# Norms by half, and the setup of the weights as steps of the plan beside graph 0's norm

## The edit

The layer norm's mean and variance, reciprocal root and shift are steps of half a layer (4 tiles), and each half's tiles wait for their own half alone. The weights' products are steps of the common plan, each with its PSUM bank, and the steps that read them wait for them. The loads are split in two sets: W, a_12, a_1 and a_2 of layer 0 first on ScalarE's queue, all others behind; on SyncE's queue x and two parts of graph 0's adjacency matrix come ahead of the weights. The raw weights lie in the buffers of the GRU's gates and of slot 1's query parts, not in slot 1's adjacency buffer, so graph 1's load of the adjacency matrix no longer waits for the products. Value products and weighted sums go in groups of 2 tiles, not 3. The planner's costs, latencies and start times are changed too.

```diff
+        loads_a = [(raw["W0"][:], p0["W"]), (raw["a_12"][:], p0["a_12"]), (raw["a_1"][:], p0["a_1"]), (raw["a_2"][:], p0["a_2"])]
+        loads_b = [
+            (w_vals[:, 0, 0:D], p0["W_2"]), (w0_1[:], p0["W_1"]), (raw["W2"][:], p2["W"]), (raw["W3"][:], p3["W_w"]),
+            (w_vals[:, 1, 0:D], p2["W"]), (raw["W_b"][:], column(p3["W_b"])), (bias3[:, 0:D], everywhere(p3["W_b"], D)),
+            (raw["ai_w"][:], p3["ai_w"].rearrange("o p -> p o")), (raw["aj_w"][:], p3["aj_w"].rearrange("o p -> p o")),
+            (raw["aib"][:], everywhere(p3["ai_b"], 1)), (raw["ajb"][:], everywhere(p3["aj_b"], 1)),
...
-        GROUPS = [range(3 * g, min(3 * g + 3, T)) for g in range((T + 2) // 3)]
+            loads_b += [(b_ih[:, g:g + 1], column(p1["b_ih"][g * D:(g + 1) * D])), (b_hh[:, g:g + 1], column(p1["b_hh"][g * D:(g + 1) * D]))]
+
+        GROUPS = [range(t, t + 2) for t in range(0, T, 2)]
...
-            "stats": {"DVE": 0.85}, "mean_var": {"DVE": 0.65}, "rstd": {"POOL": 1.95}, "shift": {"DVE": 0.17},
...
-            "gate": {"PE": 1.05}, "gate_out": {"ACT": 0.69}, "r_n": {"DVE": 0.7}, "n_sum": {"DVE": 0.7}, "n": {"ACT": 0.72},
...
+            "stats": {"DVE": 0.8}, "mean_var": {"DVE": 0.33}, "rstd": {"POOL": 2.0}, "shift": {"DVE": 0.2},
...
+            "gate": {"PE": 1.4}, "gate_out": {"ACT": 0.64}, "r_n": {"DVE": 0.65}, "n_sum": {"DVE": 0.61}, "n": {"ACT": 0.68},
...
-        LATENCY = {"PE": 0.25, "ACT": 0.08, "DVE": 0.08, "POOL": 0.1, "SP": 0.1}
+        LATENCY = {"PE": 0.25, "ACT": 0.15, "DVE": 0.15, "POOL": 0.15, "SP": 0.1}
...
-                step("mean_var", k, L, after=[("stats", k, L, h) for h in range(H)])
-                step("rstd", k, L, after=[("mean_var", k, L)])
-                step("shift", k, L, after=[("rstd", k, L)])
-                for t in range(0, T, 2):
-                    step("h_nat", k, L, t, after=[("shift", k, L)] + [before("store", kp, h) for h in range(H) if L == "att0"])
+                    step("mean_var", k, L, h, after=[("stats", k, L, h)])
+                    step("rstd", k, L, h, after=[("mean_var", k, L, h)])
+                    step("shift", k, L, h, after=[("rstd", k, L, h)])
+                    for t in range(h * TH, (h + 1) * TH, 2):
+                        step("h_nat", k, L, t, after=[("shift", k, L, h)] + ([before("store", kp, h)] if L == "att0" else []))
...
+            def product(*name, after=()):
+                step("setup", *name, after=list(after), takes=("bank", ("setup", *name), 1), until=[("setup_out", *name)])
+                step("setup_out", *name, after=[("setup", *name)])
+
+            step("setup_out", "bias", after=[])
+            product("W0T")
+            product("a12W", after=[("setup_out", "W0T")])
+            product("g0", after=[("setup_out", "a12W")])
+            product("v0", after=[("setup_out", "W0T")])
+            product("W3")
+            product("W2T")
+            product("v23", after=[("setup_out", "W2T"), ("setup_out", "bias")])
+            for g in range(3):
+                product("w_hh", g)
+                product("w_ih", g)
+            for l in range(GRU_LAYERS):
+                product("weight", l)
+                product("wg_in", l, after=[("setup_out", "weight", l)] + [("setup_out", "w_ih", g) for g in range(3)])
+
+        list_setup_steps()
         for k in range(GRAPHS):
             list_steps(k)
+        LANDED = {("setup", "W0T"): 5.5, ("load_adj", 0, 0): 2.5, ("load_adj", 0, 2): 8.0}
+        LANDED |= {name: 13.0 for name in needs if name[0].startswith("setup") and name[1] in ("bias", "W3", "W2T", "w_hh", "w_ih", "weight")}
+        EARLY = [("load_x", 0, h) for h in range(H)] + [("load_adj", 0, c) for c in range(2)]
 
...
-            rank = {name: ahead[name] + (HEAD_START if name[1] % 2 == 0 else 0.0) for name in needs}
-
-            free = {"PE": 27.0, "DVE": 27.0, "ACT": 10.0, "POOL": 3.0, "SP": 4.0}
+            rank = {name: ahead[name] + (HEAD_START if name[0].startswith("setup") or name[1] % 2 == 0 else 0.0) for name in needs}
+
+            free = {"PE": 3.0, "DVE": 1.0, "ACT": 9.0, "POOL": 3.0, "SP": 0.7}
...
-                        at = max([space, free[e]] + [end[n] + (LATENCY[engine_of[n]] if engine_of[n] != e else 0.04) for n in needs[name]])
+                        at = max([space, free[e], LANDED.get(name, 0.0)] + [end[n] + (LATENCY[engine_of[n]] if engine_of[n] != e else 0.04) for n in needs[name]])
...
             pe.wait_ge(*ident_ready.at("ident"))
-            pe.wait_ge(loaded_w, 16 * N_LOADS)
...
+                name = (what,) if i is None else (what, i)
+                if what == "W0T":
+                    pe.wait_ge(loaded_a, 16 * len(loads_a))
+                elif what in ("W3", "W2T", "w_hh", "w_ih", "weight"):
+                    pe.wait_ge(loaded_b, 16 * len(loads_b))
+                take("setup", *name)
+                to = bank_of("setup", *name)
+                if what in ("W0T", "W3", "W2T"):
...
             def do_vals(k, L, g):
+                if k < 2 and g == 0:
+                    pe.wait_ge(loaded_b, 16 * len(loads_b))
+                    for what in (("v0",) if L == "att0" else ("v23", "W3")):
+                        pe.wait_ge(*made("setup_out", what))
...
+            for dst, src in loads_a:
+                act.dma_start(dst, src).then_inc(loaded_a, 16)
+            for dst, src in loads_b[0::2]:
+                act.dma_start(dst, src).then_inc(loaded_b, 16)
+
...
             def q_hi(k, h):
                 act.wait_ge(*made("q", k, h))
+                if k < 2:
+                    act.wait_ge(*made("setup_out", "v0"))
+                    act.wait_ge(*made("setup_out", "v23"))
...
+            def setup_out(what, i=None):
+                name = (what,) if i is None else (what, i)
+                if what == "bias":
+                    dve.wait_ge(loaded_b, 16 * len(loads_b))
...
+                def split(hi, lo, src):
+                    dve.tensor_copy(hi, src).then_inc(*dve_s.done("split", *name))
+                    dve.wait_ge(*dve_s.last())
+                    return dve.tensor_tensor(lo, src, hi.bitcast(F32), ALU.subtract)
+
+                if what in ("W0T", "W2T"):
+                    m = dve.tensor_copy(raw[what][:], got[:, 0:P])
+                if what == "W3":
+                    m = dve.tensor_copy(w_vals[:, 2, 0:D], got[:, 0:P])
...
+            def do_mean_var(k, L, h):
+                dve.wait_ge(*made("stats", k, L, h))
+                for t in range(h * TH, (h + 1) * TH):
                     m = dve.bn_aggr(mean_var[k][:, t, :], stats[k][:, t, :])
-                m.then_inc(*signal("mean_var", k, L))
-
-            def do_shift(k, L):
-                dve.wait_ge(*made("rstd", k, L))
-                dve.scalar_tensor_tensor(shift[k][:], mean_var[k][:, :, 0], -1.0, rstd[k][:], ALU.mult, ALU.mult).then_inc(*signal("shift", k, L))
+                m.then_inc(*signal("mean_var", k, L, h))
+
+            def do_shift(k, L, h):
+                dve.wait_ge(*made("rstd", k, L, h))
+                dve.scalar_tensor_tensor(tiles_of(shift[k], h), mean_var[k][:, h * TH:(h + 1) * TH, 0], -1.0, tiles_of(rstd[k], h),
+                                         ALU.mult, ALU.mult).then_inc(*signal("shift", k, L, h))
 
             def h_nat_pair(k, L, t0):
...
-                if k == 1 and c == 0:
-                    sp.wait_ge(*weights.at("all"))
...
-            early = [("load_x", 0, h) for h in range(H)]
-            for what, *at in early:
+            for what, *at in EARLY:
                 do[what](*at)
-            for dst, src in loads[0::2]:
-                sp.dma_start(dst, src).then_inc(loaded_w, 16)
+            for dst, src in loads_b[1::2]:
+                sp.dma_start(dst, src).then_inc(loaded_b, 16)
```

More of the change, by code:

```diff
@@ L72, in build @@
         scores = sb("scores", [P, SCORES, N])
-        gru_hn = [sb(f"gru_hn{k}", [P, N]) for k in SLOTS] * PAIRS
+        gru_hn_at = (nc.sbuf_base + 31) // 32 * 32
+        sb("gru_hn_place", [P, 2 * N + 8])
+        gru_hn = [nc.alloc_sbuf_tensor_at(f"gru_hn{k}", [P, N], F32, offset=gru_hn_at + 4 * N * k) for k in SLOTS] * PAIRS
         turned = sb("turned", [P, 2, N])
@@ L476, in _ @@
             pe.wait_ge(*ident_ready.at("ident"))
-            pe.wait_ge(loaded_w, 16 * N_LOADS)
[L479 to L491, removed]
-            pe.wait_ge(*weights.at("copies2"))
-            for l in range(GRU_LAYERS):
-                pe.matmul(bank(l)[:, 0:3 * D], raw["weightT"][:, l, :], raw["w_ihT"][:], start=True, stop=True).then_inc(*setup_pe.done("wg_in", l))
-            pe.matmul(bank(3)[:, 0:P], raw["a_12"][:], raw["W0T"][:], start=True, stop=True).then_inc(*setup_pe.done("a12W"))
-            pe.matmul(bank(4)[:, 1:2], raw["W0T"][:], raw["a_2"][:], start=True, stop=True)
-            pe.matmul(bank(4)[:, 2:3], raw["W0T"][:], raw["a_1"][:], start=True, stop=True)
-            pe.matmul(bank(4)[:, 3:4], raw["W2T"][:], raw["a2"][:, 0:1], start=True, stop=True)
```

(124 more changed lines are left out.)

148 lines of the change are left out of this document (55 added, 93 removed).

## The program it belongs to

```python
h = jnp.maximum(_layernorm(x, axis=-1), 0.0)
x = x + _L0_gnn_ref(h, adj, ...)   # softmax(where(adj>0, leaky(Ax' + Ay + h W a_12 (h W)'), NEG)) @ h @ W_2 + h @ W_1, elu
h = jnp.maximum(_layernorm(x, axis=-1), 0.0)
x = x + _L1_gnn_ref(h, adj, ...)   # 3 times: m = h @ weight[i]; aggr = A' @ m; h = gru_cell(aggr, h, w_ih, w_hh, b_ih, b_hh)
h = jnp.maximum(_layernorm(x, axis=-1), 0.0)
x = x + _L2_gnn_ref(h, adj, ...)   # Wh = h @ W; softmax(where(adj>0, (Wh@a1) + (Wh@a2)', NEG)) @ Wh, elu
h = jnp.maximum(_layernorm(x, axis=-1), 0.0)
x = x + _L3_gnn_ref(h, adj, ...)   # Wh = h @ W_w' + W_b; softmax(where(adj>0, leaky(Wh@ai' + (Wh@aj')'), NEG)) @ Wh, elu
```

## Baseline

| | before |
|---|---|
| median of 3 runs | 1357.48 us (1356.47 to 1357.85) |
| the profiled execution, its span | 1354.85 us, 1353.1 us |
| mean granted TensorE clock | 0.957 of full speed |
| PE busy | 1196.3 us, 88% of the span |
| VectorE (DVE) busy | 1021.2 us, 75% |
| ScalarE (ACT) busy | 792.3 us, 59% |
| GpSimd (POOL) busy | 318.7 us, 24% |
| adjacency load of 1 MB, issue to landing | 9.1 us, median of 32 |
| x load of 256 KB, issue to landing | 2.9 us, median of 16 |

### Its profile

One profiled execution on the slowest core, in us unless ns is written; L12 is line 12 of the kernel. 1 busy time (PEld: TensorE's weight loads), 2 busy tenths in 40 slices (PEclk: granted clock), 3 DMA queues, 4 the chain that ended last, 5 costly groups with the idle time before them and its releaser, 6 DMA issues. The chain is left out here.

```text
span 1353.1 us, 22489 instructions
## 1 busy us (share of the span) xinstructions
PE 1196.3 (88%) x7732; PEld 1053.3 (78%) x7732; DVE 1021.2 (75%) x2583; ACT 792.3 (59%) x1104; POOL 318.7 (24%) x148
## 2 busy tenths in 40 slices
PE   2899989898998979999999888999999897978677
PEld 1788877787778869988778777998778797956467
DVE  4985677877678899777678799876777798654666
ACT  0666565574456767775456667765456677733346
POOL 5920012601011188000110189200110072001000
PEclk9899989998999989999999898999999998989788
DMA  8100300100320010000203010000030000000000
GB/s 270 43 1 1 125 1 1 32 1 1 124 97 29 1 32 16 17 1 1 95 30 126 1 32 16 18 1 1 6 120 1 1 9 25 17 0 1 1 1 16
DMA packets 30222, 44.51 MB, mean 33 GB/s; under 512 B 3360, under 2 KB 21920, under 8 KB 30112
## 3 DMA queue, kind: packets, MB, share of 16 engines
q1 hardware_dynamic: 27984, 42.54, 8.8%
q10 hardware_dynamic: 2128, 0.53, 0.2%
HBM read 38.87 MB, written 4.19 MB: 32 GB/s over the span
## 5 line engine op out<-in xcount | busy, mean ns | idle before, releaser
L599 PE MATMUL psum<-vals,turned 128*128 128x129 f32 x3072 | 407.2, 278 | 8.0 <-DVE turned L897 6.0
L599 PEld LDWEIGHTS psum<-vals,turned 128*128 128x128 f32 x3072 | 380.3, 194 | 17.4 <-DVE turned L897 7.9
L588 PE MATMUL psum<-ident,scores 128*128 128x128 f32 x1536 | 234.3, 286 | 58.3 <-ACT scores L701 51.9
L879 DVE CUSTOM_DVE_ANT_0 scores<-psum,mask 128x1024 f32<-128x1024 f32 x192 | 233.7, 1219 | 40.4 <-PE psum L588 18.6
L588 PEld LDWEIGHTS psum<-ident,scores 128*128 128x128 f32 x1536 | 190.8, 148 | 70.9 <-ACT scores L701 46.5
L701 ACT ACTIVATE scores<-scores,shift_by 128x1024 f32<-128x1024 f32 x192 | 216.5, 1143 | 32.9 <-DVE shift_by L889 25.8
L707 ACT ACTIVATE turned<-psum 128x512 f32<-128x512 f32 x248 | 144.7, 593 | 105.1 <-PE psum L588 103.7
L694 ACT ACTIVATE scores<-scores,s_col 128x1024 f32<-128x1024 f32 x128 | 146.2, 1146 | 66.7 <-DVE vals L865 31.7
L999 POOL TENSOR_SCALAR rstd<-mean_var 128x8 f32<-128x8 f32 x32 | 7.3, 228 | 666.0 <-DVE mean_var L812 624.7
L616 PE MATMUL psum<-edges,part_hi 128*128 128x512 f32 x384 | 154.6, 403 | 0.3 <-ACT extra L673 0.3
L616 PE MATMUL psum<-edges,part_lo 128*128 128x512 f32 x384 | 152.1, 396 | 0.0
(11 more groups left out here) (140 smaller groups left out, 2049.6 us busy)
## 6 DMA issues: line engine op xcount, KB each, us to landing
adj_in<-in_adj SPq DMA_DIRECT2D x32, 1024.0 KB, 9.1
xs<-in_x SPq DMA_DIRECT2D x16, 256.0 KB, 2.9
out_x<-h_nat SPq DMA_DIRECT2D x16, 256.0 KB, 2.8
raw_w_ih<-in_L_gnn_w_ih ACTq DMA_DIRECT2D x1, 192.0 KB, 4.5
raw_w_hh<-in_L_gnn_w_hh SPq DMA_DIRECT2D x1, 192.0 KB, 4.7
raw_weight<-in_L_gnn_weight SPq DMA_DIRECT2D x1, 192.0 KB, 5.0
raw_W<-in_L_gnn_W ACTq DMA_DIRECT2D x1, 64.0 KB, 2.9
raw_a<-in_L_gnn_a ACTq DMA_DIRECT2D x1, 64.0 KB, 3.3
```

The source lines that it names most:

```text
L588: m = pe.transpose(tile_of(to, i), tile_of(scores_of(k, L, t), h * TH + i), ident[:])
L599: m = pe.matmul(acc(k, L, t), tile_of(turned_of(k, L, t), i), vals[k][:, i, :], start=t % 3 == 0 and i == 0, stop=i == T - 1, skip_group_c ...
L879: dve.tensor_tensor_reduce(scores_of(k, L, t), logit.rearrange("p b n -> p (b n)"), mask[k][:, t, :], 1.0, LOWEST, ALU.add, ALU.max, top[k ...
```

## Forecast, written ahead of the run

The prediction took PE as busiest in the middle (1049 of 1140 us) and VectorE as pacing the start. 1357.5 - 14 (start) - 2 (end) - 3 (middle) gave 1338.5 us, range 1325 to 1349.

## On the chip

The edit saved 2.6% of the run time.

| | before | after |
|---|---|---|
| median | 1356.97 us (4 runs) | 1321.72 us (1320.29 to 1322.93, 4 runs) |
| ratio of after to before | | 0.974, 95% interval 0.9723 to 0.9756 |
| span of the profiled execution | 1353.1 us | 1320.8 us |

A forecast was written before the change was run, and what follows sets the result against it.

The forecast's parts named there:

- The start: Setup and graph 0's first stage: statistics start once x lands, giving VectorE about 10 us, filled holes 3 to 5: 14 us.
- VectorE as the pace of graph 0's first stage: Graph 0's first stage: VectorE, busy 14.75 of 15 us from 45 to 60 us, sets the time, not PE.
- The weights: Weight loads at the start: sharing the DMA with the first adjacency loads, they land 1 to 2 us later.
- The end: End of the run, where no other graph fills in: norms by halves shorten the chain, 1 to 2 us; 2 in the sum.
- The middle: Middle of the run: halves and the plan's new costs take 3 us from PE's 91 us of holes.
- 20 us of holes to the bad: Middle, strongest way to slower: the new plan's order raises PE's holes from 91 to 111 us, 1361 us; slower had chance 0.04.
- its 5: Gain forecast outside the start: 2 us at the end and 3 us in the middle.

## Afterwards

### Why the prediction was wrong

**The main cause.** The kernel took 1321.7 us for 1357.0. It gained those 35.3 us because the start moved forward, and more because the plan, made anew for norms by halves, groups of two and new costs, leaves PE fewer holes (the time in which PE multiplies nothing) while the two graphs fall into step and at the tail. The start is 8 to 9 us. The other 26 to 27 us come with the new plan and its pieces. The halves are needed for most of them: with a half's tiles again waiting for both halves the changed kernel took 1343.2 us, and 1360.0 with its plan otherwise kept. With groups of three it took 1334.4 us, in one draw of the plan, and there PE's holes did not grow. The new costs alone on the old kernel took 1355.7 us against 1355.8. With the old costs the changed kernel took 1361.5 us and, in a second draw, 1341.4; but in both of these runs ScalarE made none of the 64 value copies, 40 of which it made in the changed kernel, so they don't tell what the costs are worth. The losses by whole norm and groups of three, 21.5 and 12.7 us, add up to more than the 26 to 27 us, so the gain cannot be split into shares of the parts. Two smaller parts of the change were never undone: a half's tiles of a new graph wait for the store of their own half alone, and the loads of graph 1's adjacency matrix no longer wait for the products of weights (issued from 16.09 us, before from 25.36).

**The start, forecast at 14 us, gave 8 to 9 us.** VectorE starts on the norm at 4.25 us instead of 25.36, and by 80 us PE was 8.3 us of work ahead. With the setup put back in front, the plan kept, the kernel was 14.9 us slower, which looks like the forecast; but that run's norm started at 31.22 us, 5.9 us later than before the change, and without those it is about 9 us, an estimate. The forecast took VectorE as the pace of graph 0's first stage, and the trace agrees: it is busy 7.00 of the 7 us from 28 to 35, while PE, 21 us sooner at its first transpose, got its first score tile only 4.6 us sooner. A detail was missed: part of that is the plan's doing, which put later weights' products ahead of logits whose last operand was ready 13 us earlier.

**The weights, forecast 1 to 2 us later, landed 3.8 us later.** VectorE's copy that needs the last one started at 17.82 instead of 14.04 us, with 2 MB of adjacency loads ahead on SyncE's queue. The forecast put the delay down to shared bandwidth. The issues were late as well: that of the last weight load ended at 13.30 us instead of 8.08. A transfer on ScalarE's queue slowed too: w_ih took 7.6 us to land instead of 4.5. The Trainium skill, in "DMA: Bandwidth & Descriptors", section "Issuing engines are not separate DMA queues", says that DMAs started from different engines run on the same 16 DMA engines and interleave; this trace agrees, as the adjacency loads were SyncE's, though w_ih also stands later on its own queue now.

**The end, forecast at 2 us, held within a microsecond by windows.** PE's holes in the last 104 us fell from 32.5 to 29.7 us, and its idle time ahead of the last norm's transposes from 7.49 to 5.50 us. From the last even graph's store on the holes fell by 5.1 us.

**The middle, forecast at 3 us, is the step that failed.** The forecast took 3 us out of PE's 91 us of holes between 110 us and 104 us from the end, for the halves and the new costs together. Those holes fell by 19.5 us: 6.2 us from 110 us to the last store of graph 0, 8.0 us from there to the last store of graph 2, 3.0 us from there to that of graph 6, and 2.3 us behind it. So 3 us is what the steady part gave, where another graph fills the gaps, and even there the time fell by only 1 us, from 620 to 619 us. The mis-sized part is the ramp, in which graph 2 starts beside a half-done graph 1: from the store of graph 0 to that of graph 2 the kernel took 281 us before and 260 after, and that gain stays to the end. Two kinds of waits fell in the middle: PE's waits for softmax tiles from 41.5 us (longest 8.6) to 15.4 (longest 1.5), and those for normalised tiles from 14.1 to 6.5 us. A third rose, that for the GRU's new state, from 10.3 to 21.9 us. The forecast allowed a new plan 20 us of holes to the bad and, with the halves, 3 us to the good; nearly 20 us came on the good side.

Taken as a sum, the start came out 5 to 6 us below its 14 and the rest 21 to 22 us above its 5, so two terms missed in opposite ways.

What stays open is what the costs are worth in the changed kernel. Besides the value copies, the old table prices a half's mean and variance at 0.65 us, which is what the whole took (8 tiles in 0.62 us), so the planner sees more VectorE work than there is. No run changed one of these alone. Open too is why PE's busy time is 7 to 13 us longer, for the same 7732 matmuls, in the runs with the whole norm, the old costs or groups of three than in the changed kernel.

### What to carry to other kernels

When a planner places the work at build time, smaller pieces and a table of costs that fits them come as one change: here the costs alone brought nothing, and the pieces with a table that no longer fitted them took 1341 and 1362 us, for 1322. When a table is put back to test it, count what each engine does in the trace as well: here 40 copies had moved to another engine with it. Judge such a change in several draws of the plan (a rank constant moved by 1 to 2%), as a single draw moved the time by 2 to 20 us. And size a term for the middle of a run by events, such as the stores of each graph: that shows whether a gain repeats with every graph or comes once, in the ramp, as here.

### What the runs showed of the hardware

The power step of the reciprocal root on GpSimd costs more in two halves than whole. On 4 columns it took 1073 ns, on 8 columns 1668 ns: half the columns took 0.64 of the time, and two halves cost 2.1 us for 1.7. A line through the two gives about 0.5 us that does not depend on the columns, an estimate:

```profile
L1061 POOL TENSOR_TENSOR rstd<-rstd,minus_half 128x4 f32<-128x4 f32 x64 | 68.7, 1073 | 5.3
```

Issuing a transfer can itself take long when much is in flight. On SyncE the issue of this load took 0.49 us before the change, and 2.49 us with 2 MB of adjacency loads ahead of it:

```profile
7.77 2.49 SPq L1110 DMA_DIRECT2D raw_weight<-in_L_gnn_weight  x1
```
